# Moving the third hop of a graph layer beside the next batch's transposition

## The edit

Other places for hops, stores and reloads.

The first hop moves beside the message blocks, the second beside the gates and layer 1's norm, and the third into the next period, beside the transposition of the batch after; finish and finish_b then stand beside the first two aggregations. The reload moves from the start of the period to the aggregation and layer 0's norm, and the store moves from the convolution to the message blocks. Row sums are kept for four batches rather than three. The last two periods, which have no layers 0 and 1, get an order of their own. The work itself stays.

```diff
@@ -330,18 +330,23 @@
                 steps = [("conv1", "norm2"), ("conv2_0", "norm2_b"), ("conv2_1", "x3T", 0),
                          ("conv2_3", "x3T", 1), ("conv2_5", "h3", 0), ("conv2_6", "h3", 1),
                          ("conv2_9", "split", -1)]
-                for k, tags in enumerate((
-                        ("conv2_12", "conv2_14", "conv2_b", "unit1"),
-                        ("unit6", "unit8", "unit10", "unit12"),
-                        ("cand1", "end3", "end5", "end7"))):
+                for k, tags in enumerate((("unit1", "unit4", "unit7", "unit10"),
+                                          ("gate1", "gate5", "end3", "end5"))):
                     steps += [(tag, "hop", k, g) for g, tag in enumerate(tags)]
-                    if k < 2:
-                        steps.append((("unit3", "unit15")[k], "split", k))
-                steps += [("row1", "finish"), ("rows", "finish_b")]
+                    steps.append((("unit13", "project")[k], "split", k))
+                steps += [(tag, "reload", j) for j, tag in enumerate(
+                    ("agg0", "agg1", "agg2", "agg3", "sum", "norm0", "norm0_b", "x1T"))]
                 at = {}
                 for tag, name, *args in steps:
-                    at[tag] = [(name, c, *args)]
+                    at.setdefault(tag, []).append((name, c, *args))
                 return at
+
+            def last_hop(c):
+
+                if not 0 <= c < B:
+                    return {}
+                at = {f"adj{2 * g + 1}": [("hop", c, 2, g)] for g in range(4)}
+                return at | {"agg0": [("finish", c)], "agg1": [("finish_b", c)]}
 
             def layers(a, then):
 
@@ -367,12 +372,12 @@
                              4: [("s_parts", a, 1)], 5: [("message_in", a, 0)],
                              6: [("s_sides", a, 0)], 7: [("message_in", a, 1)], 8: [("s_sides", a, 1)],
                              9: [("message_in_b", a)]}.get(j, [])
-                    if j < 8:
-                        extra = extra + [("keep", a, j)]
                     then(f"conv2_{j}", ("conv2", a, j), *extra, w=0.45)
                 then("conv2_14", w=0.6)
                 then("conv2_b", ("conv2_b", a), w=0.8)
                 units = [[] for _ in range(UNITS + 3)]
+                for j in range(8):
+                    units[j + 1].append(("keep", a, j))
                 for u in range(UNITS):
                     units[u].append(("unit", a, u))
                     units[u + 1].append(("unit_halves", a, u))
@@ -404,26 +409,36 @@
 
             def alone(c, then):
 
-                then("start", w=17)
+                first = [tag for tag, steps in hops(c).items() if steps[0][0] == "reload"]
+                for tag in last_hop(c - 1):
+                    if c < B - 1:
+                        then(tag, w=2)
+                for tag in first:
+                    if c == B - 1 or tag not in last_hop(c - 1):
+                        then(tag, w=0)
+                then("start", w=6)
                 for tag in hops(c):
-                    then(tag, w=1.3)
-                    if tag[:4] in ("conv", "row1"):
-                        then("", w=1.3)
+                    if tag not in first:
+                        then(tag, w=1.3)
+                        if tag[:4] in ("conv", "row1"):
+                            then("", w=1.3)
+                for tag, steps in last_hop(c).items():
+                    then("", *steps, w=1.3)
 
             def plan():
 
 
                 parts, quarters = [], []
                 for b in range(-1, B + 1):
-                    weights, beside = [], hops(b - 1)
+                    weights, beside = [], last_hop(b - 2) if b < B else {}
+                    for tag, steps in hops(b - 1).items():
+                        beside[tag] = beside.get(tag, []) + steps
 
                     def then(tag, *steps, w=1.0):
                         early = []
                         if b < 0 and tag == "x0T":
                             early = [("fetch_x", 0), ("fetch", 0, 0), ("fetch", 0, 1), ("fetch", 0, 2)]
                         parts.append(early + list(steps) + beside.get(tag, []))
-                        if 0 <= b - 1 and 3 <= len(weights) <= 10:
-                            parts[-1].append(("reload", b - 1, len(weights) - 3))
                         weights.append(w)
 
                     if b + 1 < B:
...
```

More of the change, by code:

```diff
@@ L153, in gnn_stack_kernel @@
         m_hi, m_lo = y_hi[:, :, 0:D], y_lo
-        rinv3 = sb("rinv", [P, 3, T])
+        rinv4 = sb("rinv", [P, 4, T])
         stats = sb("stats", [P, T, 6])
@@ L1271, in aggregate @@
                     .then_inc(S["l0_pre"], 1)
-                dve.tensor_scalar(rinv3[:, a % 3, tiles], q[:, :, D], NS * ROW_EPS, None, add)\
+                dve.tensor_scalar(rinv4[:, a % 4, tiles], q[:, :, D], NS * ROW_EPS, None, add)\
                     .then_inc(S["rs_made"], 1)
@@ L1279, in norm0 @@
                 made(dve, "rs_made", a, 4)
-                dve.reciprocal(rinv3[:, a % 3, :], rinv3[:, a % 3, :]).then_inc(S["rinv_made"], 1)
+                dve.reciprocal(rinv4[:, a % 4, :], rinv4[:, a % 4, :]).then_inc(S["rinv_made"], 1)
                 wait_apart(dve, (S["l0_sum"], count("l0_sum", a, 4)))
@@ L1516, in hop @@
                     ins = dve.scalar_tensor_tensor(
-                        vk[:, t, :], q[:, i * P:(i + 1) * P], rinv3[:, b % 3, t:t + 1],
+                        vk[:, t, :], q[:, i * P:(i + 1) * P], rinv4[:, b % 4, t:t + 1],
                         vk[:, t, :], mul, add)
```

## What the kernel has to compute

```python
x = _layernorm(x + L0(x, adj))      # adj @ x, weights, relu
x = _layernorm(x + L1(x))           # convolution of 17 taps, messages, gates
x = _layernorm(x + L2(x, adj))      # attention of 4 heads over adj
x = _layernorm(x + L3(x, adj))
def L3(h, adj):
    curr = h @ W.T
    adj_norm = adj / (adj.sum(axis=2, keepdims=True) + EPS)
    out = conv_w[0] * curr
    for k in range(1, 4):
        curr = adj_norm @ curr
        out = out + conv_w[k] * curr
    return leaky_relu(out + conv_b)
```

## The kernel as it stood

| what | before |
|---|---|
| profiled execution | 2109.17 us, span 2107.4 us |
| busy: TensorE, VectorE, ScalarE | 76%, 63%, 60% |
| mean granted TensorE clock | 0.884 |
| TensorE on hop_hi and on hop_lo, 24 hops | 276.2 us and 269.5 us |
| first aggregation's VectorE work (L1270 to L1276), middle batch | 948.23 to 949.12 us |

### Profiler output for the unedited kernel

One profiled execution on the slowest core, in us unless ns is written; L12 is line 12 of the kernel. 1 busy time (PEld: TensorE's weight loads), 2 busy tenths in 40 slices (PEclk: granted clock), 3 DMA queues, 4 the chain that ended last, 5 costly groups with the idle time before them and its releaser, 6 DMA issues. The chain is left out here.

```text
span 2107.4 us, 41094 instructions
## 1 busy us (share of the span) xinstructions
PE 1607.8 (76%) x16483; PEld 1150.6 (55%) x16483; DVE 1328.4 (63%) x2993; ACT 1266.9 (60%) x1918; POOL 165.6 (8%) x176
## 2 busy tenths in 40 slices
PE   3685577767987798877987688877988788867854
PEld 2423543464656655555656656555656656645744
DVE  2364457666767576766767576776767576775632
ACT  2232456775577656765677556775577656777730
POOL 0000000001002000011002000011002000030021
PEclk9797788888999799988999799988999799977978
DMA  3201320152003510163003520163003510032020
GB/s 110 101 0 59 122 101 11 60 201 111 22 11 131 181 71 11 51 221 111 12 21 104 207 71 12 51 221 111 15 17 108 204 71 11 21 118 94 22 91 11
DMA packets 57829, 172.69 MB, mean 82 GB/s; under 512 B 7786, under 2 KB 17544, under 8 KB 57512
## 3 DMA queue, kind: packets, MB, share of 16 engines
q1 hardware_dynamic: 55336, 161.68, 21.5%
q0 software_dynamic: 2304, 8.39, 1.1%
HBM read 123.77 MB, written 37.88 MB: 77 GB/s over the span
## 5 line engine op out<-in xcount | busy, mean ns | idle before, releaser
L905 PE MATMUL psum<-ident,work 128*128 128x128 f32 x2048 | 339.0, 306 | 86.5 <-ACT work L991 49.3
L905 PEld LDWEIGHTS psum<-ident,work 128*128 128x128 f32 x2048 | 263.6, 157 | 156.4 <-ACT work L991 67.2
L1133 ACT ACTIVATE work<-work,ebias 128x1024 f32<-128x1024 f32 x256 | 294.1, 1149 | 71.9 <-DVE ebias L1449 71.9
L1127 ACT ACTIVATE work<-work,sl 128x1024 f32<-128x1024 f32 x256 | 292.5, 1150 | 42.8 <-DVE zmax L1432 42.6
L1432 DVE CUSTOM_DVE_ANT_0 work<-escore,sr 128x1024 f32<-128x1024 f32 x256 | 309.7, 1215 | 1.8 <-PE psum L905 1.1
L685 PE MATMUL psum<-vk_hl,hop_hi 128*128 128x128 f16 x3072 | 276.2, 222 | 22.9 <-DVE vk L1516 12.6
L991 ACT ACTIVATE work<-psum 128x1024 f32<-128x1024 f32 (+1 forms) x256 | 225.4, 881 | 109.5 <-PE psum L685 83.7
L685 PE MATMUL psum<-vk_hl,hop_lo 128*128 128x128 f16 x1536 | 269.5, 222 | 0.0
L685 PEld LDWEIGHTS psum<-vk_hl,hop_hi 128*128 128x128 f16 x3072 | 244.1, 100 | 38.0 <-DVE vk L1516 16.0
L637 POOL TENSOR_SCALAR rstd<-mv 128x8 f32<-128x8 f32 x32 | 18.0, 563 | 1861.7 <-DVE mv L1234 1861.7
L1220 DVE TENSOR_TENSOR side<-side 128x512 f16<-128x512 f32 (+1 forms) x144 | 107.7, 748 | 86.0 <-ACT side L991 85.5
(11 more groups left out here) (185 smaller groups left out, 3162.2 us busy)
## 6 DMA issues: line engine op xcount, KB each, us to landing
side<-in_adj SPq DMA_DIRECT2D x64, 512.0 KB, 4.9
escore<-in_adj SPq DMA_DIRECT2D x64, 512.0 KB, 4.2
kept_hi<-t_hi SPq DMA_DIRECT2D x32, 512.0 KB, 6.2
kept_lo<-t_lo SPq DMA_DIRECT2D x32, 512.0 KB, 6.2
sr<-kept_rows SPq DMA_DIRECT2D x32, 512.0 KB, 6.4
hop_hi<-kept_hi SPq DMA_DIRECT2D x32, 512.0 KB, 7.5
hop_lo<-kept_lo SPq DMA_DIRECT2D x32, 512.0 KB, 8.7
side<-in_x SPq DMA_DIRECT2D x8, 512.0 KB, 4.0
```

The costliest lines, as they stand in the source:

```text
L905: last = pe.transpose(q[:, col(j)], zbuf[:, i % H, col(4 * end + j)], ident[:, :])
L1127: act.activation(zbuf[:, h, :], zbuf[:, h, :], ACT.Prelu, bias=sl2[:, b % 2, t, h:h + 1], scale=1.0, alpha=SLOPE2) .then_inc(S["leaky_made ...
L1133: act.activation(zbuf[:, h, :], zbuf[:, h, :], ACT.Exp, bias=ebias[:, t % 2, h:h + 1], scale=1.0, accum_out=rsum[:, t, h:h + 1]) .then_inc ...
```

## Measured

The edit cost 1.4% of the run time.

The changed kernel takes 2140.17 us (median, 2138.2 to 2141.05) against 2110.88 us for the kernel before on the same chip: a ratio of 1.0143, interval 1.0125 to 1.0162, or 29.3 us more. The profiled execution spans 2137.5 us, 30.1 us more than before; the executed work is the same.

The account below looks back on a forecast made before the run. What binds changes along a batch: TensorE before the gates' end, mutual engine waits in transposition. Five batches at about +3 us, one at -8, the last scores +4: about +11, or 2121 us; predicted 2120 us, range 2072 to 2152.

Parts of the forecast that it names:

- the busy stretch: From layer 0's norm to the end of the gates: taking one hop out returns perhaps 7 to 9 us a batch.
- the transposition stage: Before layer 0's norm: the third hop moved in adds about 6 us a batch, partly repaid if the clock rises.
- the hold: GpSimd, closing an older batch, comes free at about 970 us, 5 us after layer 0's norm asks; five batches.
- the end of the program: Last batch of scores, which gets a fourth hop: +4 us.
- the price of 8 us for a hop: A hop costs only some 8 us of time, since it mostly fills TensorE's waits; from 239.6 against 216.3 us.
- The faster outcome: Hop fits into transposition waits near clock 1.0, six batches give back 10 us or more: about 2070 us; faster 0.32.
- 22.7 us of TensorE: TensorE work of one hop, taken as 545.7 us over 24 from the table.

## Review

### Why the prediction was right in direction and 20 us short

The prediction said 2120 us, about 11 us slower; the kernel became 29.3 us slower. The hold on GpSimd that it named is what the runs show as the main cause, so the direction was no accident. The sizes were wrong in all four terms of its sum: the busy stretch (-48 us predicted, -27 measured), the transposition stage (+30, +15), the hold (+25, +33) and the end of the program (+4, +9). The first is the step that failed most: the price of 8 us for a hop. It alone is wrong by 21 us; that the second erred the other way by 15 us is luck (21 - 15 + 8 + 5 = 19 us, from +11 to +30).

**The main cause: GpSimd's hold ahead of layer 0's norm.** The change puts the closing of an older batch (scaling, storing the output, waiting for the store, copying x) on GpSimd ahead of layer 0's norm of a newer one, and GpSimd works in order. In five batches the norm's statistics lie ready (at 967.0 us in the middle batch) while GpSimd is held until 975.4 us, nearly all of it in a wait of 8.5 us for the store; ScalarE waits 10.4 us for the result, against 3.4 before. Over the whole span that wait of ScalarE grew from 41.5 to 74.9 us. With the wait and the copy put behind layer 0's norm, and nothing else, the time fell from 2140.2 to 2106.3 us; with the hold put into the old kernel, and no hop moved, it rose from 2111.6 to 2134.0 us. So the hold costs 33.9 us in the changed kernel, more than the whole loss of 29.3 us; in the old kernel, where the store's wait was shorter (5.6 us in the middle batch), it cost 22.4 us. The Trainium skill, "Trainium Architecture — The Big Picture", section "What this means for kernel authors", says that engines run independently until a semaphore ties them; this trace agrees, and shows the other half of it: within one engine an unrelated wait of 8.5 us stands in front of everything listed after it.

**Its size: 5 us a batch predicted, some 7 measured.** The prediction let GpSimd come free at about 970 us in the middle batch; it came free at 975.4. GpSimd began the closing at 954.3 us, not at 951.5: the batch's last sum (2.4 us of VectorE, 946.9 to 949.4) and an aggregation stand ahead of its statistics. Scaling took 8.3 us, not 6.9, and the store's wait 8.5 us, not 7.8. That was 25 us predicted against 33.9.

**The busy stretch gave back less: 27 us, not 48.** The prediction took 8 us for each of six batches out of the stretch from layer 0's norm to layer 1's. Between GpSimd's marks for the two, the middle batch took 154.2 us before (968.87 to 1123.10) and 149.4 after (977.98 to 1127.37); first the marks before, then the later one after:

```profile
968.87 0.20 POOL L649 TENSOR_TENSOR shift<-mv,rstd 128x8 f32<-128x8 f32 x1
...
1123.10 0.24 POOL L637 TENSOR_SCALAR rstd<-mv 128x8 f32<-128x8 f32 x1 [133.52 <-DVE mv L1234]
```

```profile
1127.37 0.23 POOL L652 TENSOR_SCALAR rstd<-mv 128x8 f32<-128x8 f32 x1 [128.68 <-DVE mv L1249]
```

Summed over six batches the gain is 27.2 us, 4.5 us a batch. The 8 us were a third of what a batch with three hops takes more than one without (239.6 against 216.3 us from norm to norm). But the batch without hops also lacks the rest of the last layer: by the program's list its transposition, weights, splits, reloads and closing stand beside a batch together with the hops, and so does the norm after the attention. That difference is not the price of three hops. With seven eighths of the third hop's matmuls left out in its old place, this stretch became only 1.0 us a batch shorter. How the 4.5 us divide among the hops, the stores and the reloads, which all moved, was not tried. The faster outcome that the prediction also named, about 2070 us, needed 10 us or more a batch from this stretch.

**The transposition stage took less: 3 us a batch, not 6.** From layer 1's norm to the statistics of the next layer 0's norm the mean of five batches is 79.4 us before (76.6 to 81.1); after it is about 82.4. The granted clock in the transposition rose from 0.76 to 0.92 in the middle batch, as the prediction allowed for. That is 15 us against 30.

**The last two periods cost 9.3 us, not 4.** From layer 1's norm of the last batch to the end: 274.0 us before (1833.40 to 2107.4) and 283.3 after (1854.16 to 2137.5). The loss lies between the first mark and the next norm, 73.3 us against 58.9; what follows it is 5.1 us shorter. With the copy put behind layer 0's norm the end takes 283.2 us too, so the hold is not its cause. What is, was not tested: the batch of scores that gets a fourth hop lies there, and so does the new order of those parts.

The sum, from marks of the two profiles: -27.2 + 15 + 33 + 9.3 = +30.1 us, where the 33 is what remains of the stretch from layer 1's norm to the end of the next layer 0's norm (463.4 us after less 415.2 before, over five batches, less the 15). The span rose by 30.1. Without the hold the moves win little: 2106.3 against 2111.6 us, a ratio of 0.9972 (0.9958 to 0.9987).

**The price of a hop was misread.** The prediction took "22.7 us of TensorE" for a hop by adding the busy times of the matmuls on the high and on the low halves. Those overlap: the 269.5 us of the low halves lie inside the 276.2 us of the high ones. In the rows below a matmul is 0.22 us long and the next starts some 0.06 us after it. TensorE's timeline after the change, first and last rows of one group of 48 matmuls:

```profile
916.99 0.27 PE L700 MATMUL psum<-vk_hl,hop_hi 128*128 128x128 f16 x2
...
919.61 0.22 PE L700 MATMUL psum<-vk_hl,hop_lo 128*128 128x128 f16 x1
919.67 0.61 PE L920 MATMUL psum<-ident,work 128*128 128x128 f32 x4
```

The group lasts 2.8 us, so a hop 11.4 us. From the first of its 48 starts to the last it is 2.62 us, so they are 55.7 ns apart, at a granted clock of 1.00 in these rows (2.4 GHz); the Trainium skill, "TensorE: Matmul & The Clock Gate", section "Wait — 56ns, not 53.3ns?", gives 55.6 ns for such matmuls at the full clock, and the trace agrees. The prediction's argument that 24.8 and 22.7 us must meet in 36 us was therefore wrong: it was 24.8 and 11.4, together some 36 us, and with the clock risen to 0.92 TensorE was busy 30.1 of 35 us.

**And leaving its matmuls out saved nothing.** With seven eighths of the third hop's matmuls left out in five batches the kernel took 13.9 us more in the new place (2120.2 against 2106.3) and 5.7 us more in the old (2116.4 against 2110.6). In the new place the granted clock of the middle batch's transposition fell from 0.93 to 0.70 when they went. So the work that a hop puts on TensorE, on which the prediction priced the transposition stage, does not by itself give the time of that stage. Why the stage is 3 us longer with the hop beside it stays open.

### What to carry to other kernels

When work moves to another place in an in-order program, follow it on every engine it touches, the least busy one above all: GpSimd was busy 8% of the span, and one wait for a store on it, placed ahead of a norm in five batches, cost 33.9 us, where the new places without it won some 5. Put a wait for a DMA behind the short step that others wait for, not ahead of it. Before pricing matmuls by a busy column, look in the timeline whether two groups overlap. Before dividing the difference of two periods by the number of hops, list what else the one has and the other lacks.

### What was unexpected of the hardware

Leaving out 840 matmuls (an estimate of 10 us of TensorE time in each of five batches, seven eighths of the 11.4 us of a hop) made the kernel with the copy behind the norm slower by 13.9 us, and the kernel before by 5.7 us. In the first the rows of the middle batch show a granted clock of 0.70 in place of 0.93 in the stage that lost them, and 0.94 in place of 0.97 in the 133 us behind it. The Trainium skill, "TensorE: Matmul & The Clock Gate", section "What's actually happening", says that the gate passes half or all of the 2.4 GHz pulses by how busy the array has lately been; the stages' clocks agree in direction, and no run here held the clock fixed to price it alone.

GpSimd's scaling of eight tiles took 8.3 to 8.7 us beside the aggregations and 6.9 to 7.2 us in its old place, over the same five batches, the same instructions on the same sizes; the cause was not looked for.
